# A vision-transformer block with a mixture of experts: router logits taken from the rows before they are normalised

### What is the reference?

```
h = patches(x) @ W.T + b                      # 1024 x 768 -> 1024 x 128
h = h + attention(layernorm(h))               # 8 heads, 16 tokens an image
y = layernorm(h)
n = layernorm(y) * ln_g + ln_b                # normalised a second time
logits = n @ w_r.T + b_r                      # 8 experts
v, i = top_k(logits, 2); g = softmax(v)
e_k = gelu(n @ W1[k] + b1[k]) @ W2[k] + b2[k] # 128 -> 512 -> 128
h = h + y + g[0] * e_i[0] + g[1] * e_i[1]     # the FFN's own residual y
```

### What was edited?

- The residual releases `router_rows`, which now transposes the raw `h_sb`; `to_router` is a plain copy.
- Once, ahead: the router weights are multiplied by ln_g (`wr_g`), their column means over D are taken off (`wr_c`, through a matmul with 1/D), and ln_b times the weights is added to the bias (`br_c`). A row's mean then falls out of the logits.
- `choose` multiplies the logits by the row's inverse root and then adds `br_c`.
- VectorE no longer writes `n_sb`; it computes `shift` (minus mean times root) and ScalarE writes the rows with scale and bias (`rows_normalised`), which the scatter waits for.
- Order on VectorE: `choose(0)` and `place(0)` go ahead of `once_normalised(0)` and half 1's softmax. Order on TensorE: `router_rows(0)` ahead of `score_rows(1)`, `rank(0)` ahead of the transposes of half 1's weights.

```diff
@@ GpSimd: one memset more (one_d = 1/D, CONSTS 11 -> 12)
             def scatter(half):
+                pool.wait_ge(s_norm2, half + 1)
                 pool.wait_ge(s_dest, 2 * (half + 1))
@@ TensorE
+            def centre_router():
+                pe.wait_ge(s_const, CONSTS)
+                pe.wait_ge(s_router, 32)
+                pe.wait_ge(s_wrg, 1)
+                nc.tensor.matmul(bank[2][:, 0:EXPERTS], one_d[:], wr_g[:], start=True, stop=True)
+                pe.wait_ge(s_lnb, 1)
+                nc.tensor.matmul(bank[2][:, EXPERTS:2 * EXPERTS], lnb_d[:], wr_sb[:], start=True, stop=True).then_inc(s_wrm, 1)
             def router_rows(half):
-                pe.wait_ge(s_norm, HALVES + half + 1)
-                transposes(bank[1 + half], rows_of(half), s_tr)
+                pe.wait_ge(s_res, half + 1)
+                transposes(bank[1 + half], lambda j: h_sb[:, half * HG + j], s_tr)
             def router(half):
                 pe.wait_ge(s_hht, half + 1)
+                pe.wait_ge(s_wrc, 1)
...
-                                            hh_t[:, half, j * P:(j + 1) * P], wr_sb[:], start=True, stop=True)
+                                            hh_t[:, half, j * P:(j + 1) * P], wr_c[:], start=True, stop=True)
@@ order on TensorE
             project_qk(1)
+            centre_router()
...
             scores(1)
+            router_rows(0)
+            pe.wait_ge(s_wrc, 1)
             score_rows(1)
-            pe.wait_ge(s_router, 32)
-            router_rows(0)
             router(0)
+            rank(0)
             pe.wait_ge(s_p, 2)
             transposes(bank[4], weights_of(1), s_pT)
-            rank(0)
             weighted(1)
             slots(0)
             project(1)
@@ ScalarE
-                nc.scalar.activation(hh_t[:, half], bank[1 + half][:], ACT.Identity, scale=cols_sb[:, 2:3],
-                                     bias=cols_sb[:, 3:4]).then_inc(s_hht, 1)
+                nc.scalar.activation(hh_t[:, half], bank[1 + half][:], ACT.Identity).then_inc(s_hht, 1)
+            def rows_normalised(half):
+                act.wait_ge(s_roots, half + 1)
+                for j in range(HG):
+                    g = half * HG + j
+                    last = nc.scalar.activation(n_sb[:, g, 0:D], h_sb[:, g], ACT.Identity, scale=rstd[:, 1, j:j + 1],
+                                                bias=shift[:, j:j + 1])
+                last.then_inc(s_norm2, 1)
@@ order on ScalarE
             to_router(0)
+            rows_normalised(0)
             exponentials(1)
...
             to_router(1)
+            rows_normalised(1)
             expert_round(1, 1)
@@ VectorE
-            def twice_normalised(half):
+            def twice_rooted(half):
+                if half:
+                    dve.wait_ge(s_norm2, half)
...
-                dve.wait_ge(s_tr, half + 1)
-                normalise(n_sb, h_sb, half, rstd[:, 1], s_norm)
+                nc.vector.scalar_tensor_tensor(shift[:], mv[:, :, 0], -1.0, rstd[:, 1], ALU.mult,
+                                               ALU.mult).then_inc(s_roots, 1)
...
-                    br_sb[:].unsqueeze(1).to_broadcast([P, HG, EXPERTS]), ALU.add))
+                    bc(rstd[:, 1]), ALU.mult))
+                link(nc.vector.tensor_tensor(lg[:], lg[:], br_c[:].unsqueeze(1).to_broadcast([P, HG, EXPERTS]), ALU.add))
...
+            def router_weights():
+                dve.wait_ge(s_cols, 16)
+                dve.wait_ge(s_router, 32)
+                nc.vector.tensor_scalar(wr_g[:], wr_sb[:], cols_sb[:, 2:3], None, ALU.mult).then_inc(s_wrg, 1)
+                nc.vector.tensor_scalar(lnb_d[:], one_d[:], cols_sb[:, 3:4], float(D), ALU.mult, ALU.mult).then_inc(s_lnb, 1)
+            def centred_router():
+                dve.wait_ge(s_wrm, 1)
+                nc.vector.tensor_tensor(wr_c[:], wr_g[:], bank[2][:, 0:EXPERTS], ALU.subtract)
+                nc.vector.tensor_tensor(br_c[:], bank[2][:, EXPERTS:2 * EXPERTS], br_sb[:], ALU.add).then_inc(s_wrc, 1)
@@ order on VectorE
             spread_v(0)
+            router_weights()
             below_maximum(0)
...
             spread_v(1)
+            centred_router()
             residual(0)
-            twice_normalised(0)
+            twice_rooted(0)
+            choose(0)
+            place(0)
             once_normalised(0)
             below_maximum(1)
             over_sum(1)
-            choose(0)
-            place(0)
...
             residual(1)
-            twice_normalised(1)
+            twice_rooted(1)
             transposed(1, 1)
```

More of the change, by code:

```diff
@@ L45 @@
 P_SHARE = (5, 0)
-CONSTS = 11
+CONSTS = 12
 ROUTE_BANKS = (7, 2)
@@ L75, in vit_tower @@
         br_sb = sb("br_sb", [P, EXPERTS])
+        wr_g = sb("wr_g", [P, EXPERTS])
+        wr_c = sb("wr_c", [P, EXPERTS])
+        br_c = sb("br_c", [P, EXPERTS])
+        one_d = sb("one_d", [P, P])
+        lnb_d = sb("lnb_d", [P, P])
         experts = sb("experts", [P, EXPERTS * BUNDLE])
@@ L124, in vit_tower @@
         rstd = sb("rstd", [P, 2, HG])
+        shift = sb("shift", [P, HG])
         mx = sb("mx", [P, HALVES, HI])
@@ L183, in vit_tower @@
         (s_const, s_pool, s_zeros, s_vzero, s_dve) = (sem(n) for n in ("s_const", "s_pool", "s_zeros", "s_vzero", "s_dve"))
+        (s_lnb, s_wrg, s_wrm, s_wrc, s_res, s_roots, s_norm2) = (
+            sem(n) for n in ("s_lnb", "s_wrg", "s_wrm", "s_wrc", "s_res", "s_roots", "s_norm2"))
         (s_patch, s_h, s_hbo, s_norm, s_tr, s_yt) = (
@@ L269, in _ @@
             nc.gpsimd.memset(ones8[:], 1.0).then_inc(s_const, 1)
+            nc.gpsimd.memset(one_d[:], 1.0 / D).then_inc(s_const, 1)
             nc.gpsimd.memset(both[:, :, HG], 0.0).then_inc(s_const, 1)
@@ L765, in residual @@
                 dve.wait_ge(s_o, half + 1)
-                link(nc.vector.tensor_tensor(h_sb[:, hs], bank[(7, 0)[half]][:].rearrange("p (g d) -> p g d", d=D),
-                                             hbo_sb[:, hs], ALU.add))
+                nc.vector.tensor_tensor(h_sb[:, hs], bank[(7, 0)[half]][:].rearrange("p (g d) -> p g d", d=D),
+                                        hbo_sb[:, hs], ALU.add).then_inc(s_res, 1)
+                dve.wait_ge(s_res, half + 1)
                 moments(h_sb, half)
-            def twice_normalised(half):
+            def twice_rooted(half):
+                if half:
+                    dve.wait_ge(s_norm2, half)
                 link(nc.vector.tensor_scalar(var[:, 0], mv[:, :, 1], EPS, None, ALU.add))
```

### Where does the old version spend its time?

The page is one execution under the profiler, slowest core; times in us unless marked ns, Lnnn a source line. Parts: engine busy times, 40 slices in busy tenths (PEclk is TensorE's granted clock), DMA queues, the critical chain, the costliest instruction groups (busy, mean ns, idle before and its releaser), DMA issues.

```text
span 150.0 us, 2825 instructions
## 1 busy us (share of the span) xinstructions
PE 102.8 (69%) x966; PEld 94.1 (63%) x966; DVE 79.3 (53%) x269; ACT 62.6 (42%) x189; POOL 60.2 (40%) x72
## 2 busy tenths in 40 slices
PE   0699975934763604402999999995899999998000
PEld 0589953714642505302989999994499999997000
DVE  0000889578689776400689679760345545560032
ACT  2100018346512194500167667662366676675000
POOL 8800330000000017880000038787787877877500
PEclk9999999999997555555699999999999999999955
DMA  4999999995000001116300001118411125111153
GB/s 126 337 367 355 243 152 210 382 369 196 4 0 4 0 0 36 53 53 167 101 7 0 0 0 53 60 36 221 135 57 52 35 64 175 45 52 52 52 166 114
DMA packets 18412, 17.00 MB, mean 113 GB/s; under 512 B 3168, under 2 KB 14592, under 8 KB 18400
## 3 DMA queue, kind: packets, MB, share of 16 engines
q1 hardware_dynamic: 16352, 13.60, 32.7%
q0 software_dynamic: 1472, 3.03, 6.0%
q10 hardware_dynamic: 576, 0.21, 0.5%
HBM read 11.28 MB, written 5.55 MB: 112 GB/s over the span
## 4 chain that ended last, share of the span: by engine, by line
issue 34%; POOL 33%; PE 15%; DMA 10%; DVE 2%; ACT 2%; SPq 1%; POOLq 1%; DVEq 0%
POOL pair_y L330 20%; POOL sorted_x L311 11%; PE bank L347 4%; PE bank L472 4%; DMA x_sb<-in_x_t 4%; PE bank L482 3%; DMA x_sb<-sorted_x 2%; POOL hbo_sb L302 2%; ACT hid L629 2%; DMA sorted_x<-n_sb,dest 2%; DMA pair_y<-v_sb,ids 1%; DMA v_sb<-pair_y 1%; DVE hbo_sb L886 1%; PE bank L409 1%; PE bank L458 1%
## 5 line engine op out<-in xcount | busy, mean ns | idle before, releaser
L629 ACT ACTIVATE hid<-bank,wbuf 128x128 f32<-128x128 f32 x120 | 34.1, 369 | 33.1 <-PE bank L472 33.0
L311 POOL DMA_INDIRECT sorted_x<-n_sb,dest x16 | 17.3, 1082 | 58.6 <-DVE dest L821 33.5
L330 POOL DMA_INDIRECT pair_y<-v_sb,ids x30 | 31.7, 1056 | 9.0 <-issue 7.5
L472 PE MATMUL bank<-slots_t,wbuf 128*128 128x128 f32 x240 | 32.5, 280 | 0.7 <-DVE slots_t L858 0.7
L482 PE MATMUL bank<-wbuf,hid 128*128 128x128 f32 x240 | 31.9, 276 | 0.7 <-ACT hid L629 0.7
L472 PEld LDWEIGHTS bank<-slots_t,wbuf 128*128 128x128 f32 x240 | 29.8, 196 | 1.8 <-DVE slots_t L858 1.8
L482 PEld LDWEIGHTS bank<-wbuf,hid 128*128 128x128 f32 x240 | 29.2, 192 | 1.1 <-ACT hid L629 1.1
L853 DVE COPY wbuf<-experts 128x1028 f32 x30 | 21.2, 709 | 12.6 <-PE bank L482 9.0
L347 PE MATMUL bank<-wtok_sb,x_sb 128*128 128x128 f32 x96 | 14.9, 326 | 5.2 <-DMA x_sb<-in_x_t 5.2
L347 PEld LDWEIGHTS bank<-wtok_sb,x_sb 128*128 128x128 f32 x96 | 14.1, 237 | 5.8 <-DMA x_sb<-in_x_t 5.3
L858 DVE TENSOR_SCALAR slots_t<-bank,cols_sb 128x384 f32<-128x384 f32 x10 | 6.7, 674 | 12.4 <-PE bank L458 12.4
(11 more groups left out here) (112 smaller groups left out, 112.2 us busy)
## 6 DMA issues: line engine op xcount, KB each, us to landing
experts<-in_w SPq DMA_DIRECT2D x16, 256.0 KB, 5.5
x_sb<-in_x_t SPq DMA_DIRECT2D x7, 384.0 KB, 7.5
sorted_x<-zeros SPq DMA_DIRECT2D x2, 975.0 KB, 15.5
x_sb<-sorted_x SPq DMA_DIRECT2D x2, 780.0 KB, 5.3
v_sb<-pair_y SPq DMA_DIRECT2D x8, 128.0 KB, 2.5
out_tokens<-hbo_sb SPq DMA_DIRECT2D x8, 64.0 KB, 1.7
pair_y<-v_sb,ids POOLq DMA_INDIRECT x30
x_sb<-sorted_x SPq DMA_DIRECT2D x2, 195.0 KB, 2.7
```

What stands on the lines that cost most here:

```text
L311: pool.indirect_dma_start(out=sorted_x[half], out_offset=bass.IndirectOffsetOnAxis(ap=dest[:, half, k, j:j + 1], axis=0), in_=n_sb[:, half ...
L330: pool.indirect_dma_start(out=pair_y[half], out_offset=bass.IndirectOffsetOnAxis(ap=ids[:, half, t:t + 1], axis=0), in_=y_sb[:, half, t], ...
L472: last = nc.tensor.matmul(bank[HID_BANKS[n % 2]][:, c * P:(c + 1) * P], wbuf[:, n % RING, c * P:(c + 1) * P], slots_t[:, r % 2, b * P:(b + ...
L629: nc.scalar.activation(hid[:, par, c], bank[HID_BANKS[par]][:, c * P:(c + 1) * P], ACT.Gelu, bias=wbuf[:, buf * ROUND + b, B1_AT + c:B1_AT ...
```

### How long did it take before?

| | us |
|---|---|
| median of 3 runs | 150.78 (150.55 to 152.15) |
| profiled execution | 152.07 |
| its span in the profile | 150.0 |
| TensorE (PE) busy | 102.8 (69%) |
| VectorE (DVE) busy | 79.3 (53%) |
| ScalarE (ACT) busy | 62.6 (42%) |
| GpSimd (POOL) busy | 60.2 (40%) |

### Faster or slower?

New time over old: 0.9659, so faster.

| | before | after |
|---|---|---|
| median | 151.47 us (4 runs, 150.55 to 154.86) | 145.40 us (4 runs, 144.93 to 146.97) |
| ratio, 95% interval | | 0.9659 (0.9614 to 0.9704) |
| profiled execution, its span | 152.07, 150.0 | 145.77, 144.0 |

A forecast was written before the change was run, and what follows sets the result against it. The prediction took GpSimd's serial scatters, waiting for each half's routing, to set the end, with VectorE's order limiting half 0. From 150.78 us it took 4.1 for earlier slot transposes and 0.7 for the clock: 146.0 us, range 144.4 to 147.6.

The forecast's parts named there:

- dest 5.4 us earlier: On VectorE, half 0's choice comes at 45.5 and its destinations at 50.1 instead of 55.43, 5.4 us earlier.
- The one-time work on the router weights: Centring the router weights, once and ahead, falls into idle time of both engines.
- Half 1's softmax 4.6 later: On VectorE it starts behind place(0) and the z rows, at about 51.9 instead of 47.28.
- 1.3 of the 5.4 lost: On TensorE the slot transposes wait for the weighted sum until about 66.4, leaving 4.1 of the 5.4 us.
- The clock, 0.7 counted: TensorE reaches slot transposes from continuous work; at a higher clock, transposes and projection shorten by about half, 0.7 us counted.
- ScalarE's added work in half 1 costs nothing: ScalarE's added 1.2 us in half 1 fits its idle time.
- The feared case: Logits no sooner: VectorE stands in the choice until 51, weighted sum ends near 71, about 152.5 us; slower: chance 0.03.

### Why was the prediction right?

Forecast was 146.0 us (144.4 to 147.6); the measured median is 145.4, ratio 0.9659 (0.9614 to 0.9704). A gain of 4.8 us was forecast, 5.1 is what the ratio gives.

**The main cause.** Half 0's row numbers (`dest`) come 5.5 us earlier, counted from the start of half 0's residual (14.26 to 8.71), because the choice of experts stands ahead of half 1's softmax on VectorE and the logits, taken from raw rows, are there when VectorE comes to it. Both are needed: with choice and placement put back behind that softmax and all else kept, the kernel took 151.44 us (ratio to the kernel before 0.998, 0.9935 to 1.0025), with only the order changed and the logits still taken from normalised rows, 151.05 (0.9941, 0.9888 to 0.9994).

**dest 5.4 us earlier: held.** The prediction took 4.33 us from choice to dest, plus 0.2 for the added multiply, and a choice at 45.5. The choice began at 45.07 and dest came 4.56 later. (The prediction's terms add up to 50.03, which is the 5.4; the 50.1 it prints is a slip of rounding.) ScalarE had the rows ready at 46.83, 2.8 ahead of dest. The one-time work on the router weights fell into idle time, as forecast: behind its two parts VectorE still waited 1.34 and 2.82 us for TensorE.

**Half 1's softmax 4.6 later, and 1.3 of the 5.4 lost because the transposes of half 0's sorted rows (the slot transposes) stand behind half 1's weighted sum on TensorE: held.** The softmax began 4.0 later on the clock of the trace (47.28 to 51.27), 4.2 later counted from the residual. The weighted sum ended at 65.77, and the slot transposes followed it, 4.49 earlier than before, counted from the residual; the forecast said 4.1. So of dest's 5.55 some 1.06 was lost. The rows had landed about 0.6 before (load issued at 62.50, median landing 2.6):

```profile
62.50 0.38 SPq L250 DMA_DIRECT2D x_sb<-sorted_x  x1
```

With GpSimd's scatter begun 0.55 sooner after dest, by moving the wait for the rows from GpSimd to VectorE, the transposes began no sooner (24.75 against 24.78 after the residual), so it was the weighted sum ahead of them that held them. With the z rows moved behind the softmax, which came 1.03 earlier by it, the weighted sum no longer held them; they then waited 1.79 us for the rows and nothing was won. The two limits lie side by side.

**The clock, 0.7 counted: 1.04 measured.** From the slot transposes' start to the end of the first two tiles' up-projection (16 matmuls) it was 4.98 us before (70.44 to 75.42) and 3.94 after (65.70 to 69.64). The prediction looked for it in the transposes and the projection. The transposes took 0.90 in both kernels; 0.50 came in the projection (from its start to the first expert's 1.71, then 1.21) and 0.63 in the 16 matmuls (2.58 before, 1.95 after), which it did not name; 0.09 was lost ahead of the projection. The windows view shows the granted clock (the fraction before the DMA share; 0.50 is 1.2 GHz, 1.00 is 2.4 GHz), first of the kernel before, then of the one after:

```profile
66.00:70.00 4.00, 0.00 (x0) 0.00 (x0) 0.00 (x0) 0.00 (x0) 1.69 (x2) 0.50 0.32 75
70.00:74.00 4.00, 3.56 (x17) 3.57 (x18) 1.49 (x3) 0.00 (x0) 0.00 (x0) 0.50 0.68 191
74.00:78.00 4.00, 3.66 (x32) 3.47 (x32) 3.59 (x22) 2.45 (x9) 0.00 (x0) 0.98 0.03 8
```

```profile
62.00:66.00 4.00, 3.87 (x66) 3.52 (x67) 0.00 (x0) 0.20 (x2) 0.47 (x1) 0.50 0.62 155
66.00:68.00 2.00, 2.00 (x14) 1.73 (x13) 0.71 (x2) 1.71 (x2) 0.00 (x0) 0.76 0.69 190
68.00:70.00 2.00, 1.66 (x16) 1.47 (x14) 1.91 (x9) 1.22 (x5) 0.00 (x0) 1.00 0.02 8
```

Before, TensorE was idle ahead of the slot transposes and ran them, the projection and the first matmuls at the low clock; after, the delayed weighted sum runs straight into them and the clock rises within the projection. The Trainium skill, page "TensorE: Matmul & The Clock Gate", section on the clock gate, says that the low clock is the default and that activity releases it; these rows agree (0.50 after idling, 1.00 once busy). The clock alone is not the cause: with the order alone TensorE also came warm to the experts (16 matmuls in 1.95 us, as after), and the gain was 0.6%.

**ScalarE's added work in half 1 costs nothing: held, though its size was off.** It was put at 1.2 us and is 1.64 a half; TensorE was busy 4.00 of 4.00 us from 74 to 78 all the same (first number after the length):

```profile
74.22 1.64 ACT L636 ACTIVATE n_sb<-h_sb,shift,rstd 128x128 f32<-128x128 f32 x4
```

```profile
74.00:78.00 4.00, 4.00 (x39) 4.00 (x38) 3.27 (x15) 3.75 (x13) 0.00 (x0) 1.00 0.00 0
```

With VectorE writing the rows instead, the stretch from slot transposes to half 1's dest took 16.92 us instead of 16.74, so nothing came back, though VectorE then had the work and could have held things up in its place.

**The step that was missed: the added wait on GpSimd.** The prediction let the scatter start 0.3 after dest, as before. It started 0.85 and 0.75 after. With the wait for the rows moved from GpSimd to VectorE both gaps fell to 0.30 and 0.27. In half 0 this hides behind the weighted sum; in half 1 it takes about 0.47 off what dest had gained. That the sum still came out is in part luck: the terms for the weighted sum and for the clock were each 0.3 to 0.4 too cautious, which made up for the wait.

The sum of the two profiled spans: 0.25 (the residual itself earlier) + 4.49 (slot transposes) + 1.04 (clock), which is 5.77 at half 1's dest (88.21 to 82.44), less 0.47 for the wait, plus 0.70 from shorter indirect DMAs behind it (half 1's first scatter to the end: 61.51 before, 60.81 after), gives 6.0. The 0.25 and the 0.70 are differences of two executions that no run here ties to the change (with only the wait moved, half 1's second scatter took 1.43 again; it is 1.42 before and 1.01 after); without them 5.06 is left, close to the 5.1 of the ratio.

**The feared case** (logits no sooner than before, 152.5 us) is what the order alone showed in part: VectorE stood 3.84 us for the logits and the weighted sum came 8.9 later, counted from the residual. Yet the slot transposes began only 0.14 later than before, because in the kernel before TensorE waited for the rows to about the same moment; the first expert came 0.49 earlier, at the higher clock, and the time did not rise.

### What carries over to other kernels?

Where an engine's written order puts long work between a value and its use, look for two things at once: whether the use can be moved ahead, and whether its inputs can be there by then; here the order alone was worth 0.6%, all but the order nothing that could be told from noise, both 3.4%. What is moved behind has its own consumer: follow it to where the two paths meet (here TensorE's order of weighted sum and slot transposes), since the gain is cut there. A normalisation ahead of a matmul only shifts and scales each row once the row's moments are known; both can often be applied to the small result instead, which takes the normalising of the large rows out of the path.

### What was not expected of the hardware?

- In the changed kernel a third wait ahead of GpSimd's indirect DMA, on a semaphore satisfied for over 2 us, put the first one 0.85 and 0.75 us behind the event, against 0.27 to 0.30 with two waits. The one exception is the kernel whose rows were written by VectorE: in its half 0 the rows came last (51.70) and the scatter began at 51.99, 0.29 behind, with all three waits. So it is not their number alone; by this one case it matters which of them is satisfied last. What in the engine takes the time was not tried.
- Behind the first one, half 0's indirect scatters took 0.95 to 0.96 us beside VectorE's softmax (changed kernel) or an idle VectorE (kernel before), and 1.14 to 1.19 beside its weight copies in both; in the run with the z rows behind the softmax one took 2.06 beside these rows and the copies. But with VectorE writing the rows one took 1.45 (55.96 to 57.41) with the copies beginning only at 57.31, so the copies are not the only thing that lengthens them. The Trainium skill, page "DMA: Bandwidth & Descriptors", section "SWDGE vs HWDGE vs iDMA", says that GpSimd writes descriptors to state in SBUF from which VectorE can lock it out in some of its modes; the trace agrees in direction (0.96 against 1.19), but no run here took the copies away.
- The clock that TensorE was granted in half 0's weighted sum differed between the profiled executions: from 36 to 40 us it was 0.54 after and 1.00 before, and the 64 matmuls took 3.64 us after, 1.96 before. These 1.68 us account for most of the way in which the lead of 1.94 us in the profiled execution after (softmax of half 0 at 27.63 against 29.57) shrank to 0.25 at the residual.
